# Second attention: the row maxima reach the transposed scores through two extra rows of the query stack

**Trace summary.** The page is one execution under the profiler, slowest core; times in us unless marked ns, Lnnn a source line. Parts: engine busy times, 40 slices in busy tenths (PEclk is TensorE's granted clock), DMA queues, the critical chain, the costliest instruction groups (busy, mean ns, idle before and its releaser), DMA issues.

```text
span 868.6 us, 13206 instructions
## 1 busy us (share of the span) xinstructions
PE 708.3 (82%) x4112; PEld 518.4 (60%) x4113; DVE 589.2 (68%) x1153; ACT 327.0 (38%) x564; POOL 254.1 (29%) x192
## 2 busy tenths in 40 slices
PE   3999999997699970089678998898898695289996
PEld 3778887786444420078566676676676473256764
DVE  7799999998744799945346677677677642523332
ACT  1211111111734996434236465455455432012221
POOL 4576776665000894000000100100100000035442
PEclk9999999998899995589868999999999887589999
DMA  9200000000000000000750000000000124032230
GB/s 314 74 1 0 0 0 0 0 0 0 1 0 1 0 0 0 0 0 0 255 180 2 14 14 2 12 12 0 0 0 24 48 75 193 7 89 84 92 93 12
DMA packets 24255, 34.76 MB, mean 40 GB/s; under 512 B 2014, under 2 KB 19680, under 8 KB 23968
## 3 DMA queue, kind: packets, MB, share of 16 engines
q1 hardware_dynamic: 21280, 26.23, 9.0%
q0 software_dynamic: 2944, 8.13, 3.1%
HBM read 27.80 MB, written 7.47 MB: 41 GB/s over the span
## 4 chain that ended last, share of the span: by engine, by line
PE 48%; DVE 34%; issue 10%; ACT 5%; DVEq 1%; DMA 1%; POOL 1%; ACTq 0%; POOLq 0%
DVE arena L1011 6%; PE PS L1618 6%; PE PS L1653 5%; PE PS L1858 5%; PE PS L1873 5%; PE PS L1563 4%; DVE negm L1331 4%; PE PS L1692 4%; PE PS L1774 3%; PE PS L1760 2%; PE PS L1748 2%; DVE arena L213 2%; PE PS L1762 2%; DVE arena L1148 2%; PE PS L1722 2%
## 5 line engine op out<-in xcount | busy, mean ns | idle before, releaser
L1563 PE MATMUL PS<-arena,ident 128*128 128x160 f32 x512 | 141.5, 448 | 0.0
L1563 PEld LDWEIGHTS PS<-arena,ident 128*128 128x128 f32 x512 | 105.3, 208 | 30.3
L1331 DVE TENSOR_REDUCE negm<-PS 128x2 f32<-128x512 f32 x128 | 86.5, 685 | 15.1 <-PE PS L1748 14.6
L1011 DVE TENSOR_TENSOR arena<-z,arena 128x256 f32<-128x256 f32 (+1 forms) x64 | 90.6, 1474 | 0.7 <-ACT z L682 0.7
L1618 PE MATMUL PS<-zT,wspace 128*128 (+1 forms) x192 | 84.2, 601 | 2.8 <-DVE zT L1129 2.8
L213 POOL TENSOR_TENSOR arena<-small,arena 128x768 f32<-128x768 f32 (+1 forms) x32 | 72.5, 2286 | 3.5 <-POOL small L505 3.4
L525 POOL TENSOR_SCALAR sig<-sig 128x512 f32<-128x512 f32 x24 | 47.6, 1984 | 75.7 <-ACT sig L775 73.9
L1760 PE MATMUL PS<-arena 96*128 96x256 bf16 x256 | 65.6, 282 | 2.3 <-ACT sig L865 1.8
L544 POOL CAST zT<-wspace 128x1536 bf16<-128x1536 f32 x7 | 10.3, 1469 | 190.9 <-DVE wspace L1278 190.9
L1618 PEld LDWEIGHTS PS<-zT,wspace 128*128 128x128 f32 x192 | 36.9, 193 | 48.9 <-issue 40.0
L1762 PE MATMUL PS<-sig,select_row 96*128 96x256 bf16 x256 | 65.3, 281 | 0.0
(11 more groups left out here) (238 smaller groups left out, 1442.0 us busy)
## 6 DMA issues: line engine op xcount, KB each, us to landing
arena<-in_L_ffn_W_dram SPq DMA_DIRECT2D x2, 4096.0 KB, 22.0
X<-in_x_dram SPq DMA_DIRECT2D x4, 512.0 KB, 9.2
arena<-in_ctx_dram SPq DMA_DIRECT2D x4, 512.0 KB, 9.9
rows_zx<-X SPq DMA_DIRECT2D x4, 512.0 KB, 3.6
rows_zx<-zT SPq DMA_DIRECT2D x4, 512.0 KB, 3.1
arena<-in_L_ffn_b_dram SPq DMA_DIRECT2D x1, 2048.0 KB, 7.0
sig<-in_ctx_dram SPq DMA_DIRECT2D x4, 256.0 KB, 2.7
work<-in_ctx_dram SPq DMA_DIRECT2D x4, 256.0 KB, 2.9
```

Of the source, the lines that this page charges most:

```text
L1011: ins = dve.tensor_tensor(pairs(par, b), zt[:, QR * b:QR * b + QR, :].unsqueeze(2).broadcast_to((P, QR, nk, HD)), ctx_tile(t, nk).unsqueez ...
L1331: dve.tensor_reduce(negm[:, :, h], s_bank[h % 2], AX.X, ALU.max, negate=True).then_inc(max_done, 1)
L1563: ins = pe.matmul(PS[:, par, 0:PAIRS[NB]], ident[:], prod[par][:, :, d], start=False, stop=(d == HD - 1))
```

**Starting point.**

| what | before |
|---|---|
| median of 3 runs | 871.06 us |
| the profiled execution | 870.37 us, span 868.6 us |
| TensorE matmul busy | 708.3 us (82% of the span), 4112 instructions |
| VectorE busy | 589.2 us (68%) |
| ScalarE busy | 327.0 us (38%) |
| GpSimd busy | 254.1 us (29%) |
| chain that ended last | PE 48%, DVE 34%, issue 10%, ACT 5% |

**Computes.**

```python
Q, K, V = proj(q, Wq, bq), proj(k, Wk, bk), proj(v, Wv, bv)   # 8 batches, 16 heads, 256 rows, 16 wide
scores = jnp.einsum('bhqd,bhkd->bhqk', Q, K) / jnp.sqrt(jnp.float32(dk))
attn = jax.nn.softmax(scores, axis=-1)
out = jnp.einsum('bhqk,bhkd->bhqd', attn, V)
return concat @ Wo.T + bo
```

**Change tried.** The stack of both operands gets two more rows: the keys' rows 96 and 97 hold ones, the queries' rows the negated row maximum in two bf16 parts. The parts reach them by two transfers inside SBUF for each group of four heads, issued by SyncE. The selection matmuls go. The turning of the maxima and its copy move one step later, behind the next head's scores; the transposed scores run six heads behind instead of four, weighing ten instead of eight; some side steps move. The experts' weights W1 and W2, two transfers of 4 MB before, are now loaded in eight parts each, one pair a round. GpSimd writes the ones once.

```diff
-        stackT = [[arena[0:NP6, 2048 * (2 * par + w):2048 * (2 * par + w) + 2048].bitcast(BF16)
+        stackT = [[arena[0:NP6 + 2, 2048 * (2 * par + w):2048 * (2 * par + w) + 2048].bitcast(BF16)
...
-        negT = [sigw[0:96, 1024 + 128 * k:1152 + 128 * k].bitcast(BF16) for k in range(2)]
+        negT = [sigw[0:8, 1024 + 128 * k:1152 + 128 * k].bitcast(BF16) for k in range(4)]
...
-        nst = sb("nst", [P, HP, 96], BF16)
+        nst = sb("nst", [P, 2, HP, 8], BF16)
...
-        PLAN = {1: ("turn z", "turn ctx"), 3: ("project 0", "project 1"), 5: ("back 0", "back 1"),
-                7: ("turn out", "values"), 8: ("output", "parts 0"), 9: ("parts 1",),
-                10: ("parts 2",), 11: ("parts 3", "parts 4"), 12: ("parts 5",), 13: ("parts 6",), 15: ("parts 7",)}
+        PLAN = {1: ("turn z", "turn ctx"), 3: ("project 0", "project 1"), 7: ("values",), 8: ("back 0", "back 1"),
+                9: ("parts 0", "parts 1"), 10: ("turn out",), 11: ("parts 2", "parts 3"), 12: ("output", "parts 4"),
+                13: ("parts 5",), 14: ("parts 6",), 15: ("parts 7",)}
...
+        S2_AFTER, PV_AFTER = 6, 10
...
+            for par in range(2):
+                pool.memset(stackT[par][1][NP6:NP6 + 2], 1.0).then_inc(ones_ready, 1)
+                pool.wait_ge(ones_ready, par + 1)
...
-            sp.dma_start(W1, w1_dram).then_inc(e_in, 16)
-            sp.dma_start(W2, w2_dram).then_inc(e_in, 16)
-            load_ctx(2, 0)
-            load_ctx(3, 1)
-            with sp.Fori(2, B // 2) as i:
-                load_ctx(2 * i, 0)
-                load_ctx(2 * i + 1, 1)
-
+
+            def load_max(v, g):
+
+                sp.wait_ge(negt_ready, NG * v + g + 1)
+                for k in range(2):
+                    sp.dma_start(stackT[v % 2][0][NP6 + k:NP6 + k + 1, LAG * g:LAG * (g + 1), :],
+                                 negT[g][LAG * k:LAG * (k + 1), :]).then_inc(neg_in[g], 16)
+
+            for v in range(B):
+                if v + 2 < B:
+                    load_ctx(v + 2, v % 2)
+                for g in range(NG):
+                    load_max(v, g)
+                w1 = slice(v * KD, (v + 1) * KD)
+                w2 = slice(v * K1, (v + 1) * K1)
+                sp.dma_start(W1[:, w1, :], w1_dram[:, w1, :]).then_inc(e_in, 16)
+                sp.dma_start(W2[:, w2, :], w2_dram[:, w2, :]).then_inc(e_in, 16)
...
-                    b, _, hb = lagged(v, par, h, LAG)
-                    if h == 4 and before:
+                    b, _, hb = lagged(v, par, h, S2_AFTER)
+                    if h == 7 and before:
                         take_half(v - 1, 1)
-                    if h >= LAG or before:
+                    if h == 15:
+                        take_half(v, 0)
+                    if h >= S2_AFTER or before:
...
-                part = [nst[:, :, 32 * k + LAG * g:32 * k + LAG * (g + 1)] for k in range(2)]
+                part = [nst[:, g % 2, :, LAG * k:LAG * (k + 1)] for k in range(2)]
...
+            def take_neg(v, g):
+
+                dve.wait_ge(neg_turned, NG * v + g + 1)
+                wait(dve, neg_in[g], 32 * v)
+                dve.tensor_copy(negT[g], NEGB).then_inc(negt_ready, 1)
...
+                    if h % LAG == 0 and (g or before):
+                        take_neg(v if g else v - 1, (g - 1) % NG)
...
-                    todo = planned(h, before, after)
-                    first = len(todo) - 1 if h % LAG == LAG - 1 else len(todo)
-                    first = max(first, 0)
-                    for step in todo[:first]:
-                        side_step(step, v + 1, 1 - par)
-                    if h % LAG == LAG - 1:
-
-                        dve.wait_ge(neg_turned, NG * v + g + 1)
-                        dve.tensor_copy(negT[g % 2], NEGB).then_inc(negt_ready, 1)
-                    for step in todo[first:]:
+                    for step in planned(h, before, after):
...
-                    ins = pe.matmul(s_bank[h % 2][:, q, :], stackT[par][0][:, h, P * q:P * q + P],
-                                    stackT[par][1][:, h, :], start=True, stop=True)
+                    ins = pe.matmul(s_bank[h % 2][:, q, :], stackT[par][0][0:NP6, h, P * q:P * q + P],
+                                    stackT[par][1][0:NP6, h, :], start=True, stop=True)
...
-                    pe.wait_ge(negt_ready, NG * b + h // LAG + 1)
+                    pe.wait_ge(neg_in[h // LAG], 32 * (b + 1))
                 for k in range(HP):
-                    pe.matmul(st_bank[h % 2][:, k, :], stackT[par][1][:, h, P * k:P * k + P], stackT[par][0][:, h, :],
-                              start=True, stop=False)
-                    ins = pe.matmul(st_bank[h % 2][:, k, :], select_row[:, h, :], negT[h // LAG % 2], start=False,
-                                    stop=True)
+                    ins = pe.matmul(st_bank[h % 2][:, k, :], stackT[par][1][:, h, P * k:P * k + P],
+                                    stackT[par][0][:, h, :], start=True, stop=True)
...
-                    ins = pe.transpose(NEGB[:, P * h:P * h + P], nst[:, h, :], identb[:])
+                    ins = pe.transpose(NEGB[:, P * h:P * h + P], nst[:, g % 2, h, :], identb[:])
...
-                    if h % LAG == 0 and (h >= 2 * LAG or before):
-                        weigh(*lagged(v, par, h, 2 * LAG))
-                    if h >= LAG or before:
-                        second_scores(*lagged(v, par, h, LAG))
-                    todo = planned(h, before, after)
-                    first = 1 if h == LAG - 1 else len(todo)
-                    for step in todo[:first]:
-                        side_step(step, v + 1, 1 - par, loads)
-                    if h % LAG == LAG - 1:
-                        turn_maxima(v, h // LAG)
-                    for step in todo[first:]:
+                    if h % LAG == 0 and (h or before):
+                        turn_maxima(v if h else v - 1, (h // LAG - 1) % NG)
+                    if h >= S2_AFTER or before:
+                        second_scores(*lagged(v, par, h, S2_AFTER))
+                    if h % LAG == PV_AFTER % LAG and (h >= PV_AFTER or before):
+                        weigh(*lagged(v, par, h, PV_AFTER))
+                    for step in planned(h, before, after):
...
-            second_scores(B - 1, 1, H - LAG)
-            weigh(B - 1, 1, H - 2 * LAG)
-            for h in range(H - LAG + 1, H):
+            turn_maxima(B - 1, NG - 1)
+            for h in range(H - S2_AFTER, H):
                 second_scores(B - 1, 1, h)
+                if h == H - LAG:
+                    weigh(B - 1, 1, H - 2 * LAG)
             weigh(B - 1, 1, H - LAG)
...
-            pe.wait_ge(e_in, 32)
+            pe.wait_ge(e_in, 32 * E)
```

More of the change, by code:

```diff
@@ L310, in build @@
         init_ready = sem("init_ready")
-        v_clear = sem("v_clear")
+        v_clear, v_ones = sem("v_clear"), sem("v_ones")
         zz_ready = sem("zz_ready")
@@ L322, in build @@
         neg_turned = sem("neg_turned")
+        neg_in = [sem(f"neg_in{g}") for g in range(4)]
+        ones_ready = sem("ones_ready")
         negt_ready = sem("negt_ready")
@@ L378, in lagged @@
             return (v, par, h - lag) if h >= lag else (v - 1, 1 - par, h - lag + H)
-        NEGB = s_bank[1].rearrange("p h n -> p (h n)")[0:96, 0:P * HP // 2].bitcast(BF16)
+        NEGB = s_bank[1].rearrange("p h n -> p (h n)")[0:8, 0:P * HP // 2].bitcast(BF16)
         def parts(w, name):
@@ L456, in turned_copy @@
         def turned_copy(copy, par, m, k):
-            return copy(stackT[par][m // 4][:, 4 * (m % 4):4 * (m % 4) + 4, :].rearrange("p h n -> p (h n)"),
+            return copy(stackT[par][m // 4][0:NP6, 4 * (m % 4):4 * (m % 4) + 4, :].rearrange("p h n -> p (h n)"),
                         side[k][0:NP6, :].bitcast(BF16))
@@ L535, in _ @@
             for par in range(2):
-                pool.memset(V[par][:, :, :, HD:HD + 1], 1.0).then_inc(init_ready, 1)
+                pool.memset(V[par][:, :, :, HD:HD + 1], 1.0).then_inc(v_ones, 1)
+            pool.wait_ge(v_ones, 2)
+            for par in range(2):
+                pool.memset(stackT[par][1][NP6:NP6 + 2], 1.0).then_inc(ones_ready, 1)
+                pool.wait_ge(ones_ready, par + 1)
             steps = Steps(), Steps()
@@ L887, in round_ @@
                         mid_parts(v + 1)
-                    if h == 12:
-                        take_half(v, 0)
             for step in FIRST:
@@ L910, in _ @@
             round_(B - 1, 1, after=False)
-            for h in range(H - LAG, H):
+            for h in range(H - S2_AFTER, H):
                 exp(B - 1, h)
@@ L1251, in _ @@
             residual(T - 1, 1)
-            dve.memset(nst[:], 0.0).then_inc(init_ready, 1)
             norm_stats(4)
@@ L1282, in side_step @@
                     if isinstance(v, int) and v == 0:
-                        dve.wait_ge(init_ready, 4)
+                        dve.wait_ge(v_ones, 2)
```

(2 more changed lines are left out.)

**Estimate beforehand.** TensorE's queue was taken to bound the second attention's rounds. Per round 3.5 + 1.2 - 2.1 = 2.6 us saved, 21 us in eight, less 2 us in the tail: 871 - 19 = 852 us, range 839 to 868.

**Effect.** The kernel now needs 2.5% more time.

The changed kernel takes 891.8 us (890.07 to 893.18, 4 runs) against 869.69 us for the kernel before on the same chip: ratio 1.0248, 95% interval 1.0202 to 1.0294. It is 22 us slower.

The account below looks back on a forecast made before the run.

Parts of the forecast that it names:

- TensorE's queue sets the pace: Second attention's rounds: TensorE, busy 29.15 of 32.4 us, bounds them; dropping selection matmuls gives back 3.5 us a round.
- gives back 1.2 us a round: Turning of the maxima, moved behind the next head's scores: most of 2.4 us idle in two rounds goes.
- The transfer: Small transfers inside SBUF: 2 us estimated landing, 2.1 us new standing a round, plus 2 us in the tail.
- The two ones rows cost nothing: Added rows of the score operands: no cost, because the matmul's 256 columns stay.
- The stronger rival: Small transfers land after 4.7 us: 11.7 us standing against 4.7 saved, about 925 us; slower had chance 0.09.

**Why the prediction was wrong.**

The prediction said 852 us, from 28 us of dropped matmuls and 10 us of idle time saved, less 19 us of waiting for transfers. The kernel took 891.8 us, against 869.7 us before.

**The main cause is the new order of the steps.** With that order alone, the selection matmuls kept and no transfer made, the kernel took 887.08 us against 868.07 us: 19.0 us slower. The forecast did not price it as a cost at all. Taken apart: the changed plan of side steps alone costs 9.7 us (878.98 against 869.27), the longer lags 1.0 us more (879.93 against 869.27, within the scatter of the runs), and the new place of the turning the remaining 8.3 us.

**"TensorE's queue sets the pace", so that each dropped matmul gives back what it streams: this step failed.** It was read from a busy share of 29.15 us in a round of 32.4. Leaving the selection matmuls out of the kernel before saved 6.4 us, where 256 times 0.11 us are 28. TensorE issues in order and waits in several stretches for VectorE's row maxima; there its own work is free. Steps 4 to 6 of a round took 4.84 us with the selection matmuls and without them, and 4.85 us with the two "back" steps taken out. A whole round at full clock became 1.0 us shorter (31.65 against 32.63 us) where 3.5 us of matmuls went. The plan's cost fits this: the "back" steps left a stretch where they were free, and steps 7 to 15 grew by 1.18 us a round. That they grew because TensorE's work counts in full there is not shown: without the selection matmuls these steps became only 0.6 us shorter (18.94 against 19.55 us in the first middle round, at full clock), where 2.0 us of matmuls went, and the plan reorders other side steps as well. The busy share hid this because a matmul's duration of 0.27 us covers 0.11 us of issue, so short gaps look busy.

**That the turning, moved behind the next head's scores, loses most of its idle time and gives back 1.2 us a round: half right, and the sign of the whole was wrong.** The wait for the maxima's two parts did fall, from 10.2 to 3.0 us in the six middle ones of the eight rounds. But the turned maxima lie in the second score bank. Before, the next head used the other bank while VectorE copied them out; now that head's scores are already made, and the one after must wait for the copy: 16.2 us in six rounds, 15.3 us in the kernel that had the order alone. Yet this wait is not what the late turning costs. In the trace pair that differs in the turning's place alone (both with the kernel before's matmuls, the changed plan and lags), the six middle rounds took 207.08 us with the late turning and 208.81 with the early one: one wait replaced others. The loss is in the last stretch (the last round up to the last addition into X), 62.65 us at a granted clock of 0.73 against 51.71 us at 0.91. Setting the turning back in the changed kernel returned only 2 us, within the scatter (888.20 against 868.07 us before, 20.1 us instead of 22.1), and other waits stood in place of the copy's. So the 8.3 us were measured with the selection matmuls in place and did not show in the changed kernel.

**The transfer: mechanism right, cost too large.** The forecast had 2 us for the landing and 19 us of cost. Copy to use takes 2.35 us for both transfers, and the waits for them are 17.2 us in the trace, so the waiting was sized about right. It was wrong to take it in full as a cost. With transposed scores that wait for no transfer the kernel took 883.22 us, 15.2 us above the one before instead of 22.1: 7 us. The rest came back as waits for VectorE and ScalarE. The stronger rival, small transfers that land after 4.7 us, did not happen.

**"The two ones rows cost nothing": wrong, 6.9 us.** The forecast looked at the matmul's columns and left the fill out. Two fills of 2 partitions by 4096 elements take GpSimd 7.07 us, while VectorE normalises the first batch, and its tensor_scalar operations stood until a fill ended (2.61 us instead of 0.17, and 3.75 instead of 0.73). With the same fill held until VectorE was through, the kernel took 883.24 us against 868.07, 15.2 us more instead of 22.1. The trace of the kernel before had a sign of it: beside GpSimd's fill of 1.80 us, a tensor_scalar of 128x16 took 0.90 us instead of 0.17 and ended with the fill. The Trainium skill ("SBUF — State Buffer", "SBUF: two separate sides") says that VectorE in a 2-port mode and GpSimd take a shared port pair as an exclusive lock; the operation that ends with the fill, 424.90 and 424.87 us, agrees, though the trace does not show an operation's mode.

**The clock.** In the six middle rounds before, the granted clock is 1.00, TensorE's upper level of 2.4 GHz. In the changed kernel it is 0.96: five times it fell to 1.2 GHz for a short stretch, at 557.4 us for instance right after two waits of 0.54 and 1.46 us around the turning. Of two neighbouring rounds the one with such a fall took 34.49 us, the one without 33.78: 0.7 us each, some 3.5 of the 11.0 us that the middle rounds lost. With the order alone, two rounds with such a fall took 35.39 and 35.46 us and three without 33.64 to 33.80, 1.6 us each. That the new waits bring the falls about fits their place, but was not tested alone.

What stays open: the parts add up to -6.4 + 19.0 + 7.0 + 6.9 = 26.5 us, where 22.1 were measured. So in the new order, or beside the other parts, something may be worth 4 us more than alone; which part is not shown, and the scatter of four differences could make up much of it. The loading of the experts' weights in eight parts was not tried alone. Why the plan lengthens steps 7 to 15, and why the last stretch keeps a lower clock with the late turning, is open: both were seen and neither was tried further.

**What to carry to other kernels.**

Before work is taken off the busiest engine, or moved along its queue, look stretch by stretch at who ends its waits: in a stretch that another engine sets, its work is free, and taking it out gains nothing, while moving it elsewhere can cost. A copy out of a shared PSUM bank makes the issuing engine wait if its next work goes to the same bank; but the length of a wait is not its cost: here a new wait of 15.3 us left the middle rounds no longer, and taking away 17.2 us of waits gave back 7 us. One-time fills of few partitions are not small: they take their length per partition, and on GpSimd they can hold up VectorE, so put them where VectorE is idle.

**What the runs showed of the hardware.**

- A GpSimd fill of 2 partitions by 4096 bf16 elements took 3.51 us, twice the 1.80 us of one of 128 partitions by 2048 f32: in these two the time goes with the elements of a partition, not with its bytes, of which both have 8 KB. VectorE's tensor_tensor operations during the fills (0.17 us at 421.87 and 422.08 us, 0.18 at 424.93) were not lengthened; its tensor_scalar operations were.
- The feed-forward's end moved by up to 2.1 us (417.4 to 419.5 us) between kernels equal up to there, so a difference of 2 us between two traces is not evidence of a change by itself.
- Two transfers of 2 KB inside SBUF, issued together, took 2.35 us from the end of the copy to the matmul that waited, beside loads of the experts' weights in 512 KB parts in the same rounds.
